# Attention scores two quarters at a time, one maximum over two PSUM banks

## The chip, the cores and the metric

The kernel runs on all 8 cores of one Trainium2 chip. Each core takes one of the 8 sequences of the batch, loads the same weights, and exchanges nothing with the others. The metric is device time of the slowest core in microseconds (us). Each core has a matrix engine (TensorE, PE), a vector engine (VectorE, DVE), an activation engine (ScalarE, ACT), GpSimd (POOL) and a queue for transfers (SyncE, SP). Every engine works through a list of its own in the order in which the kernel wrote it; semaphores are what holds one engine back for another.

## The reference, cut to what matters

The program is a filter (FSMN) on 512 tokens of width 128, six layers of local attention with a gated feed-forward block, and at the end a gated recurrence over the 512 tokens with a mixture of experts. The change lies in the attention, which for each of the six layers is:

```python
q, k, v = split(x @ Wqkv)                      # 16 heads of 64
q, k = l2norm(q) * qs, l2norm(k) * ksc         # then a rotation by position
sim = einsum('bhwie,bhwje->bhwij', bq, bk2) * 8.0   # windows of 32 tokens, the own and the one before
sim = where(mask, -max, sim)
attn = softmax(sim, -1)
out = einsum('bhwij,bhwje->bhwie', attn, bv2)
```

The softmax is computed as exp(rn * s - rn * max s) with the row sum beside it, then a reciprocal and a multiplication; rn is the inverse norm of the query.

## The kernel before, in words

`stage_layers` cuts the 512 tokens into 4 units of 128 tokens, so the 6 layers are 24 items. A software pipeline runs over steps: in step s, TensorE projects item s (queries and keys in four blocks `project_qk` 0 to 3, values in two blocks `project_v` of the step after), works on the scores of item s-1, on probabilities times values of item s-2 (`values`, in two halves), and on output projection, layer norm and feed-forward of item s-3 (`output`, `mean`, `variance`, `spread`, `gates`, `ups`, `ffn_output`). The order inside a step is written out by hand, once for each engine, at the end of the engine's function; nothing plans it at run time.

The 16 heads are handled in quarters q = 0 to 3 of four heads: quarters 0 and 1 are the even and the odd heads of the first eight, quarters 2 and 3 those of the last eight. The even heads lie on partitions 0 to 63 of `qT` and `kT`, the odd ones on 64 to 127. For a quarter TensorE adds the mask (line 605, a matmul with the identity over 128 rows), multiplies queries with keys (L608, four heads, two matmul instructions for each in the trace, on 64 rows), and, except in a layer's first unit, corrects the 32 first queries against the item before (L613 mask, L617 scores). The quarter's result fills one PSUM bank, `bankS[q % 2]`. VectorE then takes the maximum (`maximum`, L1077) and multiplies it by rn (`offset`, L1088); ScalarE runs four exponentials with row sums (`exponentials`, L796); VectorE inverts the sums (`invert`, L1096); VectorE (quarters 0, 1) or POOL (2, 3) multiplies (`normalise`, L481); TensorE transposes the probabilities (`turn_p`, L571), ScalarE copies them out (`copy_p`, L784). `scores` waits until the exponentials of the quarter that last used the bank are done.

What the prediction speaks of beside that: `copy_qk` (L775) copies transposed queries and keys out of PSUM; the four of a step are 0 to 3. `copy_o` (L807) copies the result of `values` out, half 0 and half 1; `output` (L652) waits for half 1 on TensorE. `square` (L759), `squares` (L1061) and `rotate` (L1030, L1036) treat the projected queries and keys. `ended` (L1163) adds the feed-forward result (`ffn_output`, L704) to x. `turn_p(3)` and `turn_qk(0)` reuse two PSUM banks in turn with the other transposes, so each waits for the copy of the transpose before the last. In a layer's last unit the weights of the next layer are split in two parts besides (L815 on ScalarE, L990 on VectorE).

TensorE's order in a step: `ffn_output`, `project_v` 0, `values` 1, `project_v` 1, scores 3, `output`, `project_qk` 0, `turn_qk` 1 and 2, `project_qk` 1, `mean`, `turn_p` 0 and 1, scores 0, `project_qk` 2, scores 1, `variance`, `turn_qk` 3, `values` 0, `turn_p` 2, `spread`, `turn_p` 3, `project_qk` 3, `turn_qk` 0, `gates`, `ups`, scores 2.

Of the kernel before, what the change touches and what calls it, by code (L numbers as in the profile page):

```python
# [8 lines left out]
ALU = mybir.AluOpType  # L9
# [5 lines left out]
P = 128  # L15
# [7 lines left out]
BANK = 512  # L23
# [323 lines left out]
def stage_layers(nc, ins, keep):  # L347
# [20 lines left out]
    with ExitStack() as ctx:  # L368
# [45 lines left out]
        bankS = [f.ps(f"bankS{i}", [P, BANK]) for i in range(2)]  # L414
# [59 lines left out]
        def weigh(eng, done, s, q, lag):  # L474

            i = item(s, lag)
            if i is None:
                return
            heads = slice(q * HQ, (q + 1) * HQ)
            eng.wait_ge(rsum_done, i * NQ + q + 1)  # L480
            eng.tensor_tensor(prob[:, heads, :], prob[:, heads, :], rsum[:, heads].unsqueeze(2).broadcast_to([P, HQ, P]),  # L481
                              ALU.mult).then_inc(done, 1)
# [50 lines left out]
        def _(pe):  # L533
# [58 lines left out]
            def scores(s, q, lag=LAG_S):  # L592
                i = item(s, lag)
                if i is None:
                    return
                u = i % UNITS

                for j in (0, 2) if q < 2 else (1, 3):
# [4 lines left out]
                bank = bankS[q % 2]  # L603
                rows = slice(q % 2 * DH, (q % 2 + 1) * DH)
                pe.matmul(bank[:, :], keep["ident16"][:, :], keep["mask"][:, min(u, 1), :], start=True, stop=False, skip_group_check=True)
                for k in range(HQ):
                    pair = q // 2 * HQ + k
                    last = pe.matmul(bank[:, k * P:(k + 1) * P], qT[rows, pair, :], kT[rows, pair, i % 2, :], start=False,  # L608
                                     stop=k == HQ - 1 and u == 0, skip_group_check=True)
                if u:  # L610

                    last_slots = lambda heads: heads.rearrange("p (k n) -> p k n", n=P)[:, :, LAST:P]
                    pe.matmul(last_slots(bank[0:WIN, :]), keep["ident16"][:, 0:WIN], last_slots(keep["mask"][:, 1, :]), start=True,  # L613
                              stop=False, skip_group_check=True)
                    for k in range(HQ):
                        pair = q // 2 * HQ + k
                        last = pe.matmul(bank[0:WIN, k * P + LAST:(k + 1) * P], qT[rows, pair, 0:WIN], kT[rows, pair, (i - 1) % 2, LAST:P],  # L617
                                         start=False, stop=k == HQ - 1, skip_group_check=True)
                last.then_inc(s_ps, 1)
# [87 lines left out]
            for s in steps():  # L707
# [5 lines left out]
                scores(s, 3, lag=LAG_S + 1)  # L713
# [17 lines left out]
                scores(s, 1)  # L731
# [16 lines left out]
                scores(s, 2)  # L748

        @block.scalar  # L750
        def _(act):
# [14 lines left out]
            def copy_qk(s, j, lag=LAG_S):  # L766
                i = item(s, lag)
                if i is None:
                    return
                src = copied(i, "t", j)  # L770

                need(act, s_ps, (i - 1) * NQ + 2 * (j % 2) + 2)
# [13 lines left out]
            def exponentials(s, q, lag=LAG_S):  # L786
                i = item(s, lag)
                if i is None:
                    return
                act.wait_ge(max_done, i * NQ + q + 1)  # L790
                if i:

                    act.wait_ge(t_ps, group("p", q, i - 1) + 1)
                for k in range(HQ):
                    place = q * HQ + k
                    last = act.activation(prob[:, place, :], bankS[q % 2][:, k * P:(k + 1) * P], ACT.Exp, bias=nmax[:, place:place + 1],  # L796
                                          scale=rn[:, i % 2, q // 2, 2 * k + q % 2:2 * k + q % 2 + 1], accum_out=psum[:, place:place + 1])
                last.then_inc(exp_done, 1)
# [57 lines left out]
            for s in steps():  # L856
# [5 lines left out]
                exponentials(s, 0, lag=LAG_S + 1)  # L862
                copy_qk(s, 3, lag=LAG_S + 1)
# [11 lines left out]
                exponentials(s, 1, lag=LAG_S + 1)  # L875
# [5 lines left out]
                exponentials(s, 2, lag=LAG_S + 1)  # L881
# [6 lines left out]
                exponentials(s, 3, lag=LAG_S + 1)  # L888
# [5 lines left out]
        def _(pool):  # L894
# [52 lines left out]
            for s in steps():  # L947
# [5 lines left out]
                add(s, 0)  # L953
                normalise(s, 3, lag=LAG_S + 1)
# [10 lines left out]
                normalise(s, 2)  # L965
# [21 lines left out]
        def _(dve):  # L987
# [82 lines left out]
            def maximum(s, q, lag=LAG_S):  # L1070
                i = item(s, lag)
                if i is None:
                    return
                n = i * NQ + q + 1
                heads = slice(q * HQ, (q + 1) * HQ)
                dve.wait_ge(s_ps, n)
                dve.tensor_reduce(smax[:, heads], bankS[q % 2][:, :].rearrange("p (h e) -> p h e", e=P), AX.X, ALU.max,  # L1077
                                  negate=True).then_inc(smax_done, 1)

            def offset(s, q, lag=LAG_S):  # L1080

                i = item(s, lag)
                if i is None:
                    return
                heads = slice(q * HQ, (q + 1) * HQ)
                dve.wait_ge(smax_done, i * NQ + q + 1)
                dve.wait_ge(rn_done, i * NQK + q // 2 + 1)
                dve.tensor_tensor(nmax[:, heads], smax[:, heads], rn[:, i % 2, q // 2, q % 2:HB:2], ALU.mult).then_inc(max_done, 1)  # L1088

            def invert(s, q, lag=LAG_S):  # L1090
                i = item(s, lag)
                if i is None:
                    return
                heads = slice(q * HQ, (q + 1) * HQ)
                dve.wait_ge(exp_done, i * NQ + q + 1)
                dve.reciprocal(rsum[:, heads], psum[:, heads]).then_inc(rsum_done, 1)  # L1096
# [81 lines left out]
            for s in steps():  # L1178
# [45 lines left out]
                maximum(s, 1)  # L1224
# [5 lines left out]
                offset(s, 1)  # L1230
# [869 lines left out]
```

## Time and profile before

| | |
|---|---|
| median of 3 runs | 1069.96 us (1069.29 to 1071.73) |
| profiled execution, its own time | 1072.86 us |
| its span on the slowest core (core 5) | 1071.0 us |
| spans of the 8 cores | 1065.7 to 1071.0 us |
| TensorE busy | 919.5 us, 86% |
| VectorE busy | 863.6 us, 81% |
| ScalarE busy | 670.6 us, 63% |
| POOL busy | 434.2 us, 41% |

The attention stage lies between about 72 us (first matmul of L605) and 672 us (last instruction of L1163) of the span; behind it runs the recurrence, which the change does not touch. In a row of the timeline the first number is the start in us from the start of the span, the second the time from there to the end of the last instruction of the row, then come engine, line, operation, output and inputs, and the number of instructions that the row merges. A matmul's end is modelled, and the next one starts before it, so the time that a group takes on TensorE is read from start to start.

### The profile page before, as it was taken

To read this page: it belongs to the slowest core of one execution; us is meant where nothing else is said; L and a number is where in the kernel's file an instruction comes from. 1 tells how busy PE (TensorE), PEld (TensorE's weight loads), DVE (VectorE), ACT (ScalarE), POOL (GpSimd) and SP (SyncE) were. 2 spreads that over 40 slices of the span, in tenths; PEclk is the share of its full clock that TensorE was granted. 3 is DMA by queue.
4 is the path that set the end of the run, shared out by engine and by line. 5 is a ranking of instruction groups with operands and counts; after the bars stand their busy time and mean duration, and the time that the engine had idled before them with its cause. 6 is when DMAs were issued, how large, how long until landed. Compare 5 with 4: busy or idle time off the path is not lost. (4 is left out here: it accounts for less than half of the span.)

```text
span 1071.0 us, 37844 instructions; the slowest of 8 cores (1065.7 to 1071.0 us)
## 1 busy us (share of the span) xinstructions
PE 919.5 (86%) x14714; PEld 735.7 (69%) x14714; DVE 863.6 (81%) x3554; ACT 670.6 (63%) x2474; POOL 434.2 (41%) x366
## 2 busy tenths in 40 slices
PE   7388999999999999999999886678878877778686
PEld 3156878878887887888788675566666666666563
DVE  7288888787788878787888722799999999999765
ACT  0136878877888888788888653455455455555433
POOL 0268677766766766677767602100000000000112
PEclk9669999989999999899999979655555555555589
DMA  3202011110201121020102000100000000000000
GB/s 107 70 10 75 21 53 28 60 53 12 76 11 54 23 73 52 12 75 12 53 14 78 11 1 1 29 5 4 3 5 4 4 4 5 4 4 5 3 0 10
DMA packets 16546, 30.10 MB, mean 28 GB/s; under 512 B 4056, under 2 KB 7408, under 8 KB 16368
## 3 DMA queue, kind: packets, MB, share of 16 engines
q1 hardware_dynamic: 16368, 27.68, 9.1%
q8 instruction: 117, 1.92, 0.7%
q14 instruction: 61, 0.50, 0.2%
HBM read 21.12 MB, written 0.26 MB: 20 GB/s over the span
## 5 line engine op out<-in xcount | busy, mean ns | idle before, releaser
L1754 DVE TENSOR_SCALAR sb_rec_scaled_w<-sb_keep_lru_w,sb_rec_state 128x128 f32<-128x128 f32 x1024 | 246.5, 281 | 1.6
L796 ACT ACTIVATE sb_lay_prob<-ps_lay_bankS,sb_lay_nmax,sb_lay_rn 128x128 f32<-128x128 f32 x384 | 171.6, 468 | 2.9 <-DVE sb_lay_nmax L1088 2.4
L541 PE MATMUL ps_lay_bankA<-sb_keep_wqkv,sb_lay_xs 128*128 128x512 f32 x432 | 143.0, 442 | 26.6 <-DVE sb_keep_wqkv L990 14.8
L912 POOL TENSOR_TENSOR sb_lay_rn<-sb_lay_floor,sb_keep_power 128x8 f32<-128x8 f32 x96 | 158.0, 1646 | 6.9 <-DVE sb_lay_floor L1068 4.5
L1800 DVE TENSOR_TENSOR_SCAN sb_rec_state<-sb_rec_factor,sb_rec_state 128x2 f32<-128x2 f32 x1024 | 143.7, 160 | 12.3 <-ACT sb_rec_factor L1660 4.4
L920 POOL TENSOR_TENSOR sb_lay_rot<-sb_lay_rot,sb_lay_rotb 128x512 f32<-128x512 f32 x96 | 123.4, 1286 | 31.7 <-DVE sb_lay_rotb L1036 31.7
L608 PE MATMUL ps_lay_bankS<-sb_lay_kT,sb_lay_qT 64*128 64x128 f32 x768 | 114.8, 291 | 0.0
L608 PEld LDWEIGHTS ps_lay_bankS<-sb_lay_kT,sb_lay_qT 64*128 64x128 f32 x768 | 96.0, 193 | 27.2 <-issue 27.2
L759 ACT ACTIVATE sb_lay_sq<-ps_lay_bankA 128x512 f32<-128x512 f32 x96 | 58.3, 608 | 73.5 <-PE ps_lay_bankA L541 73.5
L481 POOL TENSOR_TENSOR sb_lay_prob<-sb_lay_prob,sb_lay_rsum 128x512 f32<-128x512 f32 x48 | 50.4, 1050 | 132.5 <-DVE sb_lay_rsum L1096 132.5
L541 PEld LDWEIGHTS ps_lay_bankA<-sb_keep_wqkv,sb_lay_xs 128*128 128x128 f32 x432 | 74.5, 200 | 40.3 <-issue 15.1
L1447 PE MATMUL ps_keep_a0even<-sb_rec_factor,sb_rec_scaled_w 128*32 128x1 f32 x2040 | 72.5, 201 | 29.5 <-ACT sb_rec_factor L1660 6.4
L1447 PE MATMUL ps_keep_a0odd<-sb_rec_factor,sb_rec_scaled_w 128*32 128x1 f32 x2048 | 73.0, 202 | 26.1 <-DVE sb_rec_scaled_w L1754 4.8
L1660 ACT ACTIVATE sb_rec_factor<-ps_keep_a0even 128x1 f32<-128x1 f32 x256 | 43.8, 171 | 74.3 <-PE ps_keep_a0even L1447 74.2
L1660 ACT ACTIVATE sb_rec_factor<-ps_keep_a0odd 128x1 f32<-128x1 f32 x256 | 43.8, 171 | 71.3 <-PE ps_keep_a0odd L1447 71.1
L1447 PEld LDWEIGHTS ps_keep_a0even<-sb_rec_factor,sb_rec_scaled_w 128*32 128x32 f32 x2040 | 51.5, 140 | 52.1 <-DVE sb_rec_scaled_w L1754 30.8
L1447 PEld LDWEIGHTS ps_keep_a0odd<-sb_rec_factor,sb_rec_scaled_w 128*32 128x32 f32 x2048 | 52.0, 141 | 48.4 <-DVE sb_rec_scaled_w L1754 33.3
L796 ACT ACTIVATION_READ_ACCUMULATOR sb_lay_prob<-ps_lay_bankS,sb_lay_nmax,sb_lay_rn 128x1 f32 x384 | 82.0, 214 | 0.0
L1077 DVE TENSOR_REDUCE sb_lay_smax<-ps_lay_bankS 128x4 f32<-128x512 f32 x96 | 65.1, 678 | 19.6 <-PE ps_lay_bankS L617 15.7
L1447 PE MATMUL ps_rec_a1odd<-sb_rec_factor,sb_rec_scaled_w 128*32 128x1 f32 x2048 | 72.3, 200 | 4.7 <-ACT sb_rec_factor L1660 4.4
L1447 PE MATMUL ps_rec_a1even<-sb_rec_factor,sb_rec_scaled_w 128*32 128x1 f32 x2040 | 72.1, 201 | 0.9 <-ACT sb_rec_factor L1660 0.5
L1730 POOL TENSOR_TENSOR sb_rec_base<-sb_keep_x,sb_keep_xn 128x256 f32<-128x256 f32 x2 | 1.7, 837 | 175.1 <-DVE sb_rec_state L1800 175.1
(348 smaller groups left out, 2231.7 us busy)
## 6 DMA issues: line engine op xcount, KB each, us to landing
sb_keep_wraw<-att_wqkv SPq DMA_DIRECT2D x36, 256.0 KB, 6.7
sb_lay_vmix<-sb_lay_vtok SPq DMA_DIRECT2D x48, 128.0 KB, 2.3
sb_lay_wo<-att_wo SPq DMA_DIRECT2D x6, 512.0 KB, 4.8
sb_lay_w<-ffn_w SPq DMA_DIRECT2D x6, 384.0 KB, 5.1
sb_keep_wraw<-moe_w SPq DMA_DIRECT2D x6, 256.0 KB, 4.5
sb_lay_w<-ffn_w SPq DMA_DIRECT2D x6, 192.0 KB, 4.9
sb_lay_scale<-att_scale SPq DMA_DIRECT2D x6, 128.0 KB, 5.9
sb_keep_lru_w<-lru_w SPq DMA_DIRECT2D x1, 576.0 KB, 7.5
```

The costliest lines, as they stand in the source:

```text
L481: eng.tensor_tensor(prob[:, heads, :], prob[:, heads, :], rsum[:, heads].unsqueeze(2).broadcast_to([P, HQ, P]), ALU.mult).then_inc(done, 1)
L541: last = pe.matmul(bank[:, :], xs[a][:, i % 2, :], wqkv[c][:, j, :], start=(n == 0), stop=(n == 2))
L608: last = pe.matmul(bank[:, k * P:(k + 1) * P], qT[rows, pair, :], kT[rows, pair, i % 2, :], start=False, stop=k == HQ - 1 and u == 0, skip ...
L759: act.activation(sq[:, j % 2, :], bankA[j % 2][:, :], ACT.Square).then_inc(sq_done, 1)
L796: last = act.activation(prob[:, place, :], bankS[q % 2][:, k * P:(k + 1) * P], ACT.Exp, bias=nmax[:, place:place + 1], scale=rn[:, i % 2, ...
L912: pool.tensor_tensor(rn[:, i % 2, j, :], floor[:, i % 2, j, :], keep["power"][:, 0:1].broadcast_to([P, HB]), ALU.pow).then_inc(rn_done, 1)
L920: pool.tensor_tensor(rot[:, i % 2, j, :], rot[:, i % 2, j, :], rotb[:, j % 2, :], ALU.add).then_inc(added, 1)
L1077: dve.tensor_reduce(smax[:, heads], bankS[q % 2][:, :].rearrange("p (h e) -> p h e", e=P), AX.X, ALU.max, negate=True).then_inc(smax_done, 1)
L1447: last = pe.matmul(out[m:m + COLS, :], weights[:, m:m + COLS], src, start=start, stop=stop, skip_group_check=True)
L1660: act.activation(factor[n][:, 1, t:t + 1], column(n, t), ACT.Sigmoid, scale=-1.0).then_inc(kept_scaled[n], 1)
L1754: dve.tensor_scalar(scaled_w[n][:, t % 2, :], w[:, W_HF[n], :], v[n][:, t:t + 1], None, ALU.mult).then_inc(kept_scaled[n], 1)
L1800: dve.tensor_tensor_scan(state[n][:, BEFORE:TO, t + 1], factor[n][:, :, t], state[n][:, V:TO + 1, t], 0.0, ALU.mult, ALU.add).then_inc(v_d ...
```

## The change

The two PSUM banks of scores become one tensor of two banks. `scores` and `maximum`, `offset`, `invert` now work on a group g of two quarters (g = 0 is quarters 0 and 1, g = 1 is 2 and 3): TensorE writes both masks, then the heads in turn, even into the first bank and odd into the second; VectorE takes one maximum over both banks. Exponentials and normalisation still go by quarters, but all of them wait for the group. The hand-written orders change with it:

```diff
-            bankS = [f.ps(f"bankS{i}", [P, BANK]) for i in range(2)]
+            bankS = f.ps("bankS", [P, 2, BANK])
...
-            def scores(s, q, lag=LAG_S):
+            def scores(s, g, lag=LAG_S):
...
-                need(pe, exp_done, i * NQ + q - 1)
+                need(pe, exp_done, i * NQ + 2 * g)
...
+                for par in range(2):
+                    pe.matmul(bankS[:, par, :], keep["ident16"][:, :], keep["mask"][:, min(u, 1), :], start=True, stop=False,
+                              skip_group_check=True)
                 for k in range(HQ):
-                    pair = q // 2 * HQ + k
-                    last = pe.matmul(bank[:, k * P:(k + 1) * P], qT[rows, pair, :], kT[rows, pair, i % 2, :], start=False,
-                                     stop=k == HQ - 1 and u == 0, skip_group_check=True)
+                    for par in range(2):
+                        last = pe.matmul(bankS[:, par, k * P:(k + 1) * P], qT[rows[par], g * HQ + k, :],
+                                         kT[rows[par], g * HQ + k, i % 2, :], start=False, stop=k == HQ - 1 and u == 0,
+                                         skip_group_check=True)
...   (the correction of the first 32 queries in the same way)

TensorE, order of a step:
                 project_v(s, 1, lag=1)
-                scores(s, 3, lag=LAG_S + 1)
                 output(s)
...
                 scores(s, 0)
                 project_qk(s, 2)
-                scores(s, 1)
                 variance(s)
...
                 ups(s)
-                scores(s, 2)
+                scores(s, 1)

ScalarE, order of a step:
                 square(s, 2, lag=1)
                 exponentials(s, 0, lag=LAG_S + 1)
+                exponentials(s, 1, lag=LAG_S + 1)
                 copy_qk(s, 3, lag=LAG_S + 1)
                 copy_o(s, 0, lag=LAG_AV + 1)
                 copy_p(s, 2, lag=LAG_AV + 1)
                 affine, gelu 0 to 2
                 square(s, 3, lag=1)
                 copy_p(s, 3, lag=LAG_AV + 1)
-                exponentials(s, 1, lag=LAG_S + 1)
+                exponentials(s, 2, lag=LAG_S + 1)
                 copy_o(s, 1, lag=LAG_AV + 1)
                 copy_qk(s, 0)
-                exponentials(s, 2, lag=LAG_S + 1)
+                exponentials(s, 3, lag=LAG_S + 1)
                 square(s, 0)
                 copy_qk(s, 1)
                 copy_qk(s, 2)
-                exponentials(s, 3, lag=LAG_S + 1)

VectorE, order of a step:
-                invert(s, 0, lag=LAG_S + 1)
-                maximum(s, 2, lag=LAG_S + 1)
+                maximum(s, 1, lag=LAG_S + 1)
                 squares(s, 3, lag=1)
-                invert(s, 1, lag=LAG_S + 1)
-                offset(s, 2, lag=LAG_S + 1)
+                offset(s, 1, lag=LAG_S + 1)
                 shift_unit, copy_v 0, copy_v 1
-                maximum(s, 3, lag=LAG_S + 1)
-                invert(s, 2, lag=LAG_S + 1)
                 floors(s, 3, lag=1)
-                offset(s, 3, lag=LAG_S + 1)
                 attended(s)
                 normalise 0, 1
+                invert(s, 1, lag=LAG_S + 1)
                 rotate(s, 0)
                 centre(s)
                 squares(s, 0)
                 maximum(s, 0)
+                offset(s, 0)
                 squares(s, 1)
-                invert(s, 3, lag=LAG_S + 1)
-                offset(s, 0)
                 floors(s, 0)
                 rotate(s, 1)
                 epsilon, diagonal, squares 2, floors 1
-                maximum(s, 1)
                 scaling(s)
                 rotate(s, 2)
-                offset(s, 1)
+                invert(s, 0)
                 hidden 0, 1, floors 2, hidden 2
                 ended(s)
                 rotate(s, 3)

POOL, order of a step:
                 add(s, 0)
+                normalise(s, 2, lag=LAG_S + 1)
                 normalise(s, 3, lag=LAG_S + 1)
                 ln_root, root 0, add 1, root 1, add 2, root 2, norm 2, add 3
-                normalise(s, 2)
```

In the ScalarE, VectorE and POOL parts the lines that name several calls stand for the unchanged ones between.

## Rows read from the trace of the kernel before

**Rows 1.** The page's slices: TensorE busy in tenths, and its granted clock.
```profile
PE   7388999999999999999999886678878877778686
PEclk9669999989999999899999979655555555555589
```
**Rows 2.** Timeline of TensorE, one step of a middle layer.
```profile
302.07 0.93 PE L541 MATMUL ps_lay_bankA<-sb_keep_wqkv,sb_lay_xs 128*128 128x512 f32 x3
...
303.93 0.38 PE L605 MATMUL ps_lay_bankS<-sb_keep_mask,sb_keep_ident 128*128 128x512 bf16 x1
...
306.66 0.39 PE L605 MATMUL ps_lay_bankS<-sb_keep_mask,sb_keep_ident 128*128 128x512 bf16 x1
306.98 1.16 PE L608 MATMUL ps_lay_bankS<-sb_lay_kT,sb_lay_qT 64*128 64x128 f32 x8
308.06 0.23 PE L613 MATMUL ps_lay_bankS<-sb_keep_mask,sb_keep_ident 128*32 128x128 bf16 x1
308.22 0.44 PE L617 MATMUL ps_lay_bankS<-sb_lay_kT,sb_lay_qT 64*32 64x32 f32 x8
308.59 0.38 PE L667 MATMUL ps_lay_bankW<-sb_keep_mean,sb_lay_ysq 128*128 128x1 f32 x2
...
309.40 0.39 PE L638 MATMUL ps_lay_bankO<-sb_lay_pT,sb_lay_vtok 128*64 128x96 f32 x4
...
310.67 0.66 PE L571 MATMUL ps_keep_a0even<-sb_keep_ident,sb_lay_prob 128*128 128x128 f32 x4
...
311.38 0.60 PE L571 MATMUL ps_keep_a0odd<-sb_keep_ident,sb_lay_prob 128*128 128x128 f32 x4
...
314.29 0.38 PE L605 MATMUL ps_lay_bankS<-sb_keep_mask,sb_keep_ident 128*128 128x512 bf16 x1
...
316.21 0.94 PE L704 MATMUL ps_lay_bankW<-sb_lay_h,sb_lay_w 128*128 128x128 f32 x6
...
321.76 2.05 PE L652 MATMUL ps_lay_bankW<-sb_lay_oT,sb_lay_wo 128*128 128x128 f32 x16
...
325.14 0.93 PE L541 MATMUL ps_lay_bankA<-sb_keep_wqkv,sb_lay_xs 128*128 128x512 f32 x3
```
**Rows 3.** Timeline of VectorE: the same instruction, one layer apart each time.
```profile
219.39 0.35 DVE L1163 SCALAR_TENSOR_TENSOR sb_keep_x<-ps_lay_bankW,sb_lay_vec,sb_lay_xa 128x128 f32<-128x128 f32 x1 [0.20 <-PE ps_lay_bankW L704]
...
317.18 0.35 DVE L1163 SCALAR_TENSOR_TENSOR sb_keep_x<-ps_lay_bankW,sb_lay_vec,sb_lay_xa 128x128 f32<-128x128 f32 x1 [0.19 <-PE ps_lay_bankW L704]
...
410.32 0.35 DVE L1163 SCALAR_TENSOR_TENSOR sb_keep_x<-ps_lay_bankW,sb_lay_vec,sb_lay_xa 128x128 f32<-128x128 f32 x1 [0.20 <-PE ps_lay_bankW L704]
```
**Rows 4.** Timeline of VectorE in the step of rows 2.
```profile
318.79 0.66 DVE L1077 TENSOR_REDUCE sb_lay_smax<-ps_lay_bankS 128x4 f32<-128x512 f32 x1
319.37 0.68 DVE L1061 TENSOR_REDUCE sb_lay_ss<-sb_lay_sq 128x8 f32<-128x512 f32 x1
...
320.05 0.13 DVE L1088 TENSOR_TENSOR sb_lay_nmax<-sb_lay_smax,sb_lay_rn 128x4 f32<-128x4 f32 x1
```
**Rows 5.** Timeline of ScalarE in the same step.
```profile
307.82 0.53 ACT L796 ACTIVATE sb_lay_prob<-ps_lay_bankS,sb_lay_nmax,sb_lay_rn 128x128 f32<-128x128 f32 x1
...
309.56 0.68 ACT L775 ACTIVATE sb_lay_kT<-ps_keep_a0odd 128x512 f32<-128x512 f32 x1
...
316.99 0.46 ACT L796 ACTIVATE sb_lay_prob<-ps_lay_bankS,sb_lay_nmax,sb_lay_rn 128x128 f32<-128x128 f32 x1
...
319.14 0.60 ACT L807 ACTIVATE sb_lay_oT<-ps_lay_bankO 128x512 f32<-128x512 f32 x1 [0.28 <-PE ps_lay_bankO L639]
```
**Rows 6.** Windows: length, busy by engine (instructions), TensorE clock, DMA share, GB/s.
```profile
231.00:234.00 3.00, 2.17 (x20) 1.62 (x19) 3.00 (x7) 0.19 (x2) 1.11 (x2) 1.00 0.23 75
234.00:244.00 10.00, 10.00 (x69) 8.18 (x69) 5.32 (x16) 5.88 (x17) 7.05 (x6) 0.51 0.00 0
...
647.00:650.50 3.50, 0.77 (x4) 0.59 (x4) 0.60 (x4) 3.24 (x12) 0.89 (x1) 1.00 0.00 0
650.80:654.00 3.20, 3.20 (x38) 3.13 (x35) 0.57 (x2) 0.69 (x2) 0.88 (x2) 0.50 0.00 0
```

More of the change, by code:

```diff
@@ L596, in scores @@
                 u = i % UNITS
-                for j in (0, 2) if q < 2 else (1, 3):
+                for j in (g, 2 + g):
                     pe.wait_ge(t_out, group("t", j, i) + 1)
-                need(pe, exp_done, i * NQ + q - 1)
+                need(pe, exp_done, i * NQ + 2 * g)
                 if i == 0:
                     pe.wait_ge(keep["const_in"], 32)
-                bank = bankS[q % 2]
-                rows = slice(q % 2 * DH, (q % 2 + 1) * DH)
-                pe.matmul(bank[:, :], keep["ident16"][:, :], keep["mask"][:, min(u, 1), :], start=True, stop=False, skip_group_check=True)
+                rows = [slice(par * DH, (par + 1) * DH) for par in range(2)]
@@ L610, in scores @@
                 if u:
                     last_slots = lambda heads: heads.rearrange("p (k n) -> p k n", n=P)[:, :, LAST:P]
-                    pe.matmul(last_slots(bank[0:WIN, :]), keep["ident16"][:, 0:WIN], last_slots(keep["mask"][:, 1, :]), start=True,
-                              stop=False, skip_group_check=True)
+                    for par in range(2):
+                        pe.matmul(last_slots(bankS[0:WIN, par, :]), keep["ident16"][:, 0:WIN], last_slots(keep["mask"][:, 1, :]),
+                                  start=True, stop=False, skip_group_check=True)
@@ L615, in scores @@
                     for k in range(HQ):
-                        pair = q // 2 * HQ + k
-                        last = pe.matmul(bank[0:WIN, k * P + LAST:(k + 1) * P], qT[rows, pair, 0:WIN], kT[rows, pair, (i - 1) % 2, LAST:P],
-                                         start=False, stop=k == HQ - 1, skip_group_check=True)
+                        for par in range(2):
+                            last = pe.matmul(bankS[0:WIN, par, k * P + LAST:(k + 1) * P], qT[rows[par], g * HQ + k, 0:WIN],
+                                             kT[rows[par], g * HQ + k, (i - 1) % 2, LAST:P], start=False, stop=k == HQ - 1,
+                                             skip_group_check=True)
@@ L795, in exponentials @@
                     place = q * HQ + k
-                    last = act.activation(prob[:, place, :], bankS[q % 2][:, k * P:(k + 1) * P], ACT.Exp, bias=nmax[:, place:place + 1],
+                    last = act.activation(prob[:, place, :], bankS[:, q % 2, k * P:(k + 1) * P], ACT.Exp, bias=nmax[:, place:place + 1],
                                           scale=rn[:, i % 2, q // 2, 2 * k + q % 2:2 * k + q % 2 + 1], accum_out=psum[:, place:place + 1])
@@ L1073, in maximum, with offset @@
                     return
[L1074 to L1077, printed above, removed]
+                dve.wait_ge(s_ps, i * 2 + g + 1)
+                dve.tensor_reduce(smax[:, g * 2 * HQ:(g + 1) * 2 * HQ], bankS[:, :, :].rearrange("p b (h e) -> p (b h) e", e=P), AX.X, ALU.max,
                                   negate=True).then_inc(smax_done, 1)
-            def offset(s, q, lag=LAG_S):
+            def offset(s, g, lag=LAG_S):
                 i = item(s, lag)
@@ L1084, in offset, with invert @@
                     return
[L1085 to L1090, printed above, removed]
+                both = lambda t: t[:, g * 2 * HQ:(g + 1) * 2 * HQ].rearrange("p (b k) -> p b k", b=2)
+                dve.wait_ge(smax_done, i * 2 + g + 1)
+                dve.wait_ge(rn_done, i * NQK + g + 1)
+                dve.tensor_tensor(both(nmax), both(smax), rn[:, i % 2, g, :].rearrange("p (k b) -> p b k", b=2), ALU.mult).then_inc(max_done, 1)
+            def invert(s, g, lag=LAG_S):
                 i = item(s, lag)
@@ L1093, in invert @@
                     return
-                heads = slice(q * HQ, (q + 1) * HQ)
-                dve.wait_ge(exp_done, i * NQ + q + 1)
+                heads = slice(g * 2 * HQ, (g + 1) * 2 * HQ)
+                dve.wait_ge(exp_done, i * NQ + 2 * g + 2)
                 dve.reciprocal(rsum[:, heads], psum[:, heads]).then_inc(rsum_done, 1)
```

8 lines of the change are left out of this document (4 added, 4 removed).

## The prediction

> **What bounds the kernel now.** I read the slices of the page first: in the attention stage TensorE is busy nine tenths in nearly every slice, and its granted clock is near full [rows 1]. Modelled ends make a busy TensorE an unsafe sign, so I took the timeline of one step and read it from start to start [rows 2]. Projection 1 of one item starts at 302.07 and that of the next at 325.14: a step is 23.07 us, and the groups in between stand shoulder to shoulder. So before the change TensorE's own list paces the step, and the other engines wait for it (VectorE waits 0.19 to 0.20 us for L704 even in front of `ended` [rows 3]). A layer takes 93.14 us (317.18 to 410.32) where nothing disturbs it; the one before took 97.79 us (219.39 to 317.18) [rows 3]. In that one TensorE ran 10 us at half its clock, 0.51, after a stretch of 3 us in which it was busy for 2.17 only [rows 6]. One fall of the clock of that length thus costs 4.65 us.
>
> **What the change gives TensorE.** A quarter of scores costs 1.93 us from start to start: 0.32 for the mask (306.66 to 306.98), 1.08 for the eight matmuls of L608, 0.16 for L613 and 0.37 for L617 (to 308.59) [rows 2]; four of them 7.7 us, a third of the step. The new group does two quarters. The second mask costs at most another 0.32; as no change to 64 rows stands between the two, I take 0.26, so 0.58 for both. The eight matmuls of the even heads and the eight of the odd ones use different halves of the array. The trace of before has no such pair for rows; it has one for columns: `values` runs 32 matmuls of 64 columns, even and odd heads on different column halves, in 1.27 us (309.40 to 310.67), 0.04 us each, where the eight of L608, all on one half, take 0.135 us each and the small L617 ones 0.046 [rows 2]. So the 16 matmuls cost between 1.08 us (halves at once) and 2.0 us (one after the other, less one start); I take 1.25, nearer to the row for columns. The corrections: 0.22 for both L613, 0.37 to 0.65 for the L617 ones, taken as 0.4. A group is 2.4 us, between 2.2 and 3.45, and a step loses 7.7 - 4.8 = 2.9 us of TensorE's list: 20.2 instead of 23.07. If TensorE still paced, 21 full steps would bring 61 us.
>
> The Trainium skill, TensorE: Matmul & The Clock Gate, Part 3 on packing small matmuls, says that matmuls in different row groups run at the same time. By that rule the group would cost 2.2, and the step's list 19.8 us; the trace of before can't show it for rows.
>
> **What the new order makes late.** Two banks now hold one group, so group 1 can't be scored before the exponentials of both quarters of group 0 are through, and on each engine the orders put work between. I follow one turn of the item from row to row.
>
> From the start of group 0 to the start of group 1. TensorE 2.4; VectorE starts 0.1 later. The maximum of 512 costs a slot of 0.58 (318.79 to 319.37) [rows 4]; over 1024 it lies between 1.1 and 1.3, I take 1.2. Offset 0.13 and two handovers of 0.05 [rows 4]: ScalarE can start at 3.95. Four exponentials take 1.74 (307.82 to 309.56) [rows 5], so eight take 3.47, without a gap, to 7.4. Before, `copy_qk` 3 stood behind four; now it stands behind eight and is done at 8.1 (0.6 to 0.68 [rows 5]). `turn_p` 3 waits for that copy's bank. Then TensorE has 2.91 us (311.38 to 314.29) to group 1 [rows 2], which starts at 11.0. TensorE's own list there would be 2.4 + 6.5 = 8.9 (308.59 to 314.29 is 5.7, and `project_qk` 2 adds 306.66 - 303.93 - 1.93 = 0.8 [rows 2]): 2.1 us of waiting. Part of that is hidden under a second wait of the same place: `spread` needs `diagonal`, which now stands on VectorE behind the long maximum, two reductions and a rotation; it comes at about 7, before `turn_p` 3.
>
> From the end of group 1 to `output`. `ffn_output` starts at once; VectorE's `ended` starts 0.97 after it (316.21, 317.18) and the row of the maximum stands 1.61 later (318.79), with the rotation between [rows 2 to 4]. One inversion of 0.08 goes. So the maximum of group 1 starts 2.5 after the end of group 1, takes 1.2, and `squares` 3 0.6 more (as the slot of the maximum's row) before the offset: 4.4. In the kernel before, the exponentials in the slot ahead of `copy_o` 1 were those of quarter 1, scored long ago; they started at 316.99, 0.8 after `ffn_output` [rows 5]. Now the slot holds quarter 2: it starts at 4.45, is through at 6.2, and `copy_o` 1 (0.60) behind it ends at 6.8. `output` waits for that copy. TensorE's list between is `ffn_output`, two projections of values and `values` 1, 3.62 (321.76 - 316.21 = 5.55, less 1.93 for the old quarter 3) [rows 2]. So TensorE stands still for 3.2 us in one piece, once a step, and what is queued behind `output` (projection 0, transposes, projection 1) waits too.
>
> From `output` to the next group 0: 3.38 (321.76 to 325.14) and 1.86 (302.07 to 303.93), 5.24 us, where no wait is new: the exponentials of quarter 3 need 1.74 of ScalarE beside it, and the normalisation of quarters 2 and 3 on POOL stands behind `add` 0 with time to spare.
>
> The turn: 11.0 + 2.4 + 6.8 + 5.25 = 25.45 us against 23.07. A layer's first unit saves 1.2 of it (no L613, L617): 24.25. Four units: 100.6 us against 93.14, +7.5 a layer. The weights of the next layer fall into time that VectorE and ScalarE now have, so I add nothing for them (before, they stopped TensorE for some 3 us a layer: four steps of 23.07 less the 2.1 that a first unit saves are 90.2, the layer takes 93.14; without the cover that would come on top, 16 in all). From step 3 or so to the last item some 21 steps are in this turn: 5.25 layers, +39 us. Waiting for `invert` and fewer small VectorE instructions changes nothing, as VectorE idles in front of `ended` and of both maxima.
>
> The Trainium skill says in TensorEngine Tiling (Array Packing), PSUM Bottleneck, that tiling speeds up TensorE but not the emptying of PSUM; that rule speaks against this change, and the turn above is its form here.
>
> **The clock.** With 3.2 us of standstill in one piece and 2.1 in another per step, TensorE looks more often like it did in front of the two falls shown: busy 2.17 of 3 us, and 0.77 of 3.5 us [rows 6]. A fall can be short (3.2 us at 0.50 [rows 6], which costs up to half of that, 1.6 to 1.7) or long (4.65). I take one short fall a step, 21 x 1.7 = 36 us, and take back the two falls that 21 steps had before, 9 us. Ends: none (0), and a long one each step (98).
>
> Sum against the profiled execution: 1072.9 + 39 - 9 + 36 = 1139; that run lies 2.9 us above the median, so 1136 us.
>
> **The rivals.**
> A, the turn without falls, or with the few of before: 1136 - 36 = 1100. For it: the clock stayed at full through many slices with small gaps [rows 1]. Against: no gap there was as long as 3.2 us.
> B, the halves of the array do not overlap for rows (the change then does not do what it says): a group is 3.45, each turn has it twice, +2.1 x 21 = 44 us: 1180. For it: no row shows it for rows.
> C, long or double falls each step: 1100 + 98 = 1198. For it: the ten microseconds at 0.51 began after a gap of under 1 us [rows 6].
> D, faster: `output` is not late. Place: the exponentials ahead of `copy_o` 1. It decides if they are through 3.6 us after the end of group 1, and not 6.2 as I have it; that needs maximum and offset in front of `ended` and the rotation in time, not behind. Then the step is TensorE's 20.2 plus the 2.1 at `turn_p` 3 at most, 20.2 to 22.3: -1 to -2.9 x 21, with the falls gone, 1072.9 - 9 - 21 to - 61, about 1030. For it: TensorE has 2.9 us a step less to do, so whatever of the turn I have put in series by mistake turns into a gain. Against: the order on VectorE and ScalarE is fixed, and its durations are all in rows.
>
> **How the numbers follow.** My forecast has 0.38, A 0.22, B 0.15, C 0.10, D 0.12; 0.03 is left for a change within 0.2%, about what a measurement of this kernel can tell from none (losses of the turn equal to the gains). Faster 0.12, same 0.03, slower 0.85. The range holds my forecast, A and B, and reaches the edge of C: 1078 to 1200. Left out are D and what lies above 1200, together 0.2. The forecast's own range is 1115 to 1160.
>
> **What would show it.** Right: in a middle layer TensorE waits for ScalarE's `copy_o` 1 (L807) about 3 us in front of L652 in every step; the exponentials of the slot ahead wait for the offset; a wait of 1 to 2 us in front of `turn_p` 3 or `spread`; `ended` to `ended` 25 us or more; granted clock well under 0.98 in the stage. The overlap of the halves shows in 16 matmuls of L608 within some 1.3 us. Wrong: L652 directly behind `project_v` 1, or a step under 23 us; then D holds. A step of 27 us at full clock would be B.

## The result and the profile after

The changed kernel takes 1162.4 us (median, 1161.9 to 1188.0) against 1070.3 us before: 1.086 times as long, with a 95% interval of 1.084 to 1.088. (In the run at 1188.0 one die ran at a lower clock, a slow state that every kernel falls into now and then, and only undisturbed runs enter the ratios.) The prediction was 1136 us, range 1078 to 1200.

The page of the changed kernel first: busy time, TensorE in slices, its granted clock, and the costliest idle time that it lists.

```profile
PE 899.6 (78%) x14714; PEld 723.5 (62%) x14714; DVE 838.7 (72%) x3410; ACT 666.6 (57%) x2474; POOL 432.6 (37%) x366
...
PE   7378788878887878778878887667887887777686
...
PEclk9568889888888898889888988955555555555579
...
L798 ACT ACTIVATE sb_lay_prob<-ps_lay_bankS,sb_lay_nmax,sb_lay_rn 128x128 f32<-128x128 f32 x384 | 171.9, 473 | 104.1 <-DVE sb_lay_nmax L1088 104.1
```

TensorE works less than before, and all the same the program is longer: in the attention stage its slices go from nine tenths to seven and eight, and the clock is mostly at eight tenths [rows 1]. The exponentials (L798, L796 before) waited 104.1 us for the offset; before, 2.4 us. From the first `ended` (L1163) to the one 20 steps on, both profiles taken on their slowest core, it is 475.0 us before and 567.1 us after: 23.75 and 28.36 us a step. That difference, 92 us, is the loss; outside these 20 steps the rest adds up to -2 us (the start +3, the last three steps -7, from the last `ended` to the end +1), so nothing moved in the recurrence.

One step of a middle layer on TensorE, as in [rows 2]; start, duration, engine, line, and in brackets idle time and what ended it:

```profile
314.47 0.38 PE L664 MATMUL ps_lay_bankW<-sb_lay_xs,sb_keep_mean 128*128 128x128 f32 x2
...
315.56 0.59 PE L605 MATMUL ps_lay_bankS<-sb_keep_mask,sb_keep_ident 128*128 128x512 bf16 x2
316.08 1.16 PE L609 MATMUL ps_lay_bankS<-sb_lay_kT,sb_lay_qT 64*128 64x128 f32 x16
317.18 0.28 PE L616 MATMUL ps_lay_bankS<-sb_keep_mask,sb_keep_ident 128*32 128x128 bf16 x2
317.39 0.44 PE L620 MATMUL ps_lay_bankS<-sb_lay_kT,sb_lay_qT 64*32 64x32 f32 x16
317.76 0.96 PE L541 MATMUL ps_lay_bankA<-sb_keep_wqkv,sb_lay_xs 128*128 128x512 f32 x3
...
322.32 0.49 PE L678 MATMUL ps_lay_bankW<-sb_lay_diag,sb_keep_ones 128*128 128x128 f32 x2 [1.12 <-DVE sb_lay_diag L1136]
323.63 1.02 PE L571 MATMUL ps_keep_a0odd<-sb_keep_ident,sb_lay_prob 128*128 128x128 f32 x4 [0.82 <-ACT sb_lay_kT L777]
324.30 1.63 PE L541 MATMUL ps_lay_bankA<-sb_keep_wqkv,sb_lay_xs 128*128 128x512 f32 x3
...
328.18 0.59 PE L605 MATMUL ps_lay_bankS<-sb_keep_mask,sb_keep_ident 128*128 128x512 bf16 x2
...
330.39 0.94 PE L708 MATMUL ps_lay_bankW<-sb_lay_h,sb_lay_w 128*128 128x128 f32 x6
...
337.27 3.65 PE L656 MATMUL ps_lay_bankW<-sb_lay_oT,sb_lay_wo 128*128 128x128 f32 x16 [3.09 <-issue]
...
344.12 0.59 PE L605 MATMUL ps_lay_bankS<-sb_keep_mask,sb_keep_ident 128*128 128x512 bf16 x2
```

Three things are to be read here. A group is 2.20 us (315.56 to 317.76), and its 16 matmuls take 1.10 us (316.08 to 317.18), as long as eight took before (1.08). There are two standstills: 1.12 and 0.82 us in front of `spread` and `turn_p` 3, and some 3 us in front of `output` (L656, called "issue" because the semaphore wait stands by itself in TensorE's list). And in this step, right behind each of them, the same work takes nearly twice as long: `project_qk` 3 at 324.30 lasts 1.63 instead of 0.93 us, `output` 3.65 instead of 2.05. In other steps the clock fell at only one of the two places.

What the standstill at `output` waits for stands one step earlier on VectorE and ScalarE (there `ffn_output` starts at 301.84 and `output` at 308.72):

```profile
302.81 0.35 DVE L1163 SCALAR_TENSOR_TENSOR sb_keep_x<-ps_lay_bankW,sb_lay_vec,sb_lay_xa 128x128 f32<-128x128 f32 x1 [1.45 <-PE ps_lay_bankW L708]
...
304.34 1.21 DVE L1077 TENSOR_REDUCE sb_lay_smax<-ps_lay_bankS 128x8 f32<-128x1024 f32 x1
305.47 0.67 DVE L1063 TENSOR_REDUCE sb_lay_ss<-sb_lay_sq 128x8 f32<-128x512 f32 x1
306.06 0.15 DVE L1088 TENSOR_TENSOR sb_lay_nmax<-sb_lay_smax,sb_lay_rn 128x8 f32<-128x8 f32 x1
...
306.25 0.46 ACT L798 ACTIVATE sb_lay_prob<-ps_lay_bankS,sb_lay_nmax,sb_lay_rn 128x128 f32<-128x128 f32 x1 [3.55 <-DVE sb_lay_nmax L1088]
...
308.01 0.60 ACT L809 ACTIVATE sb_lay_oT<-ps_lay_bankO 128x512 f32<-128x512 f32 x1
...
308.72 2.53 PE L656 MATMUL ps_lay_bankW<-sb_lay_oT,sb_lay_wo 128*128 128x128 f32 x16 [3.09 <-issue]
```

The chain reads downwards: `ended`, (rotation), maximum, `squares` 3, offset, four exponentials, `copy_o` 1, `output`. ScalarE idled 3.55 us ahead of it.

A layer's last step has something that the others have not. On VectorE, POOL and TensorE:

```profile
358.30 0.35 DVE L1163 SCALAR_TENSOR_TENSOR sb_keep_x<-ps_lay_bankW,sb_lay_vec,sb_lay_xa 128x128 f32<-128x128 f32 x1 [0.63 <-PE ps_lay_bankW L708]
...
361.55 2.04 DVE L1088 TENSOR_TENSOR sb_lay_nmax<-sb_lay_smax,sb_lay_rn 128x8 f32<-128x8 f32 x1
363.51 0.46 DVE L1013 CAST sb_lay_xs<-sb_keep_x 64x128 fp32r<-64x128 f32 x2
...
361.23 2.34 POOL L901 TENSOR_TENSOR sb_lay_tab<-sb_keep_table,sb_lay_scale 128x1024 f32<-128x1024 f32 x1
...
366.09 3.75 PE L656 MATMUL ps_lay_bankW<-sb_lay_oT,sb_lay_wo 128*128 128x128 f32 x16 [4.96 <-issue]
```

The offset of group 1, 0.15 us in the step above, takes 2.04 here and ends (363.59) when POOL's table for the next layer does (363.57). It stands in the chain to `output`, which waits 4.96 us instead of 3.09.

The windows over the stretches of the step at 315 to 344 (columns as in [rows 6]); the last but one is the stage of the changed kernel, the last that of the kernel before:

```profile
323.90:327.30 3.40, 3.40 (x16) 3.00 (x15) 0.60 (x3) 2.22 (x4) 3.40 (x3) 0.52 0.00 0
327.50:334.00 6.50, 6.50 (x88) 5.05 (x86) 3.58 (x9) 3.14 (x6) 3.75 (x4) 1.00 0.01 3
334.00:337.00 3.00, 0.18 (x1) 0.00 (x0) 2.87 (x9) 2.19 (x9) 0.33 (x1) 1.00 0.01 3
337.40:340.40 3.00, 3.00 (x15) 3.00 (x16) 0.00 (x0) 2.03 (x9) 2.67 (x2) 0.50 0.38 87
130.00:600.00 470.00, 373.93 (x3553) 312.70 (x3551) 308.26 (x769) 317.23 (x897) 276.37 (x217) 0.88 0.13 37
...
130.00:600.00 470.00, 460.45 (x4286) 381.15 (x4285) 385.98 (x1037) 385.19 (x1078) 333.52 (x263) 0.98 0.15 43
```

In 327.5 to 334 TensorE has full clock, in 334 to 337 it stands still, in 337.4 to 340.4 it runs at 0.50. Counted over those 20 steps, the clock fell 31 times after the change and 2 times before; 126 and 20 us were spent at half. At half clock at most half of that time is lost: 63 us after the change is an upper bound for what its falls cost, an estimate.

### The profile page after: what moved, and what is told of

It is laid out like the page before. It is cut to its first block and busy times, and to the rows that moved or that the text cites. A ratio compares the mean times of both kernels' runs of the same rounds, so it can differ in the third digit from the quotient of the medians.

```text
span 1160.8 us, 37603 instructions; the slowest of 8 cores (1151.5 to 1160.8 us)
## 1 busy us (share of the span) xinstructions
PE 899.6 (78%) x14714; PEld 723.5 (62%) x14714; DVE 838.7 (72%) x3410; ACT 666.6 (57%) x2474; POOL 432.6 (37%) x366
## 5 line engine op out<-in xcount | busy, mean ns | idle before, releaser
L798 ACT ACTIVATE sb_lay_prob<-ps_lay_bankS,sb_lay_nmax,sb_lay_rn 128x128 f32<-128x128 f32 x384 | 171.9, 473 | 104.1 <-DVE sb_lay_nmax L1088 104.1
L541 PE MATMUL ps_lay_bankA<-sb_keep_wqkv,sb_lay_xs 128*128 128x512 f32 x432 | 159.8, 486 | 21.7 <-DVE sb_keep_wqkv L992 13.8
L656 PE MATMUL ps_lay_bankW<-sb_lay_oT,sb_lay_wo 128*128 128x128 f32 x384 | 76.9, 382 | 77.6 <-issue 75.6
L656 PEld LDWEIGHTS ps_lay_bankW<-sb_lay_oT,sb_lay_wo 128*128 128x128 f32 x384 | 71.4, 287 | 86.4 <-issue 86.4
L541 PEld LDWEIGHTS ps_lay_bankA<-sb_keep_wqkv,sb_lay_xs 128*128 128x128 f32 x432 | 84.2, 224 | 36.9 <-issue 14.3
L1077 DVE TENSOR_REDUCE sb_lay_smax<-ps_lay_bankS 128x8 f32<-128x1024 f32 x48 | 58.6, 1220 | 36.3 <-PE ps_lay_bankS L620 28.9
L798 ACT ACTIVATION_READ_ACCUMULATOR sb_lay_prob<-ps_lay_bankS,sb_lay_nmax,sb_lay_rn 128x1 f32 x384 | 84.0, 219 | 0.0
L1038 DVE TENSOR_TENSOR sb_lay_rotb<-ps_lay_bankA,sb_lay_tab 128x256 f32<-128x256 f32 x192 | 71.4, 413 | 0.0
L1154 DVE SCALAR_TENSOR_TENSOR sb_lay_h<-ps_lay_bankO,sb_lay_vec,sb_lay_gl 128x128 f32<-128x128 f32 x72 | 22.4, 345 | 65.6 <-PE ps_lay_bankO L698 63.4
```

Source lines behind the costliest of these rows:

```text
L541: last = pe.matmul(bank[:, :], xs[a][:, i % 2, :], wqkv[c][:, j, :], start=(n == 0), stop=(n == 2))
L656: last = pe.matmul(psWO, wo[:, l % 2, p, :], oT[:, p, :], start=(p == 0), stop=(p == NPAIR - 1))
L798: last = act.activation(prob[:, place, :], bankS[:, q % 2, k * P:(k + 1) * P], ACT.Exp, bias=nmax[:, place:place + 1], scale=rn[:, i % 2, ...
L1038: last = dve.tensor_tensor(rotb[:, j % 2, :].rearrange("p (h e) -> p h e", e=DH)[:, :, a:a + H2], part[:, :, c:c + H2], sin, ALU.mult)
L1077: dve.tensor_reduce(smax[:, g * 2 * HQ:(g + 1) * 2 * HQ], bankS[:, :, :].rearrange("p b (h e) -> p (b h) e", e=P), AX.X, ALU.max, negate=T ...
```

## The experiments

**Does the alternation make the halves of the array work at once, and does TensorE's time lie on the path?** All even heads first, then all odd:

```diff
-                for k in range(HQ):
-                    for par in range(2):
+                for par in range(2):
+                    for k in range(HQ):
                         last = pe.matmul(bankS[:, par, k * P:(k + 1) * P], ...
```
(and the same in the correction).

> The changed kernel, but in each group all even heads are multiplied first and then all odd ones, in L609 and L620; everything else stays. If the two halves of the array work at once in the changed kernel (16 matmuls of L609 in 1.10 us there), here they follow one another: 16 in about 2.0 us, L620 0.25 more, a group 1.15 longer, and as both groups lie in the turn, 2.3 x 21 = 48 us more than the changed kernel: 1205 to 1215 us. If TensorE's time were hidden in its own waiting, nothing: 1162. If only the fewer changes between 128 and 64 rows made the groups short, 16 matmuls take 1.1 us here too and the time stays at 1162.

1185.4 us (1.107 of the kernel before, 1.105 to 1.109): 23 us more than the changed kernel, half of the 48 that were expected. Its timeline of TensorE:

```profile
321.89 0.60 PE L605 MATMUL ps_lay_bankS<-sb_keep_mask,sb_keep_ident 128*128 128x512 bf16 x2
322.41 1.71 PE L609 MATMUL ps_lay_bankS<-sb_lay_kT,sb_lay_qT 64*128 64x128 f32 x16
324.05 0.28 PE L616 MATMUL ps_lay_bankS<-sb_keep_mask,sb_keep_ident 128*32 128x128 bf16 x2
```

The 16 matmuls take 1.64 us, 0.54 more than in turn, but less than the 2.0 that eight and eight in series would. The single starts inside that row show why: most are some 0.11 us apart, but the sixth (322.965) comes 6 ns after the fifth (322.959), and two more pairs are 4 ns apart; so where the two runs of heads meet, they overlap in part. That is 0.7 us a group with the correction, 1.4 a step, 29 us in 21 steps, and 23 were measured (the clock fell 23 times instead of 31 in 20 steps). So the overlap is real, alternating is what makes it complete, and TensorE's time in the groups does lie on the path.

**What do the falls of the clock cost?** Thrown-away matmuls where TensorE stands still:

```diff
+                fill(s, 12, x_ffn, 0)
                 output(s)
...
                 turn_p(s, 2)
+                fill(s, 4, var_done, 1)
                 ...
                 spread(s)
```
`fill` runs that many 128x128 matmuls of two constants into the quarter of `bankW` that `ffn_output` uses later. So that it writes there only when nobody reads that bank, it waits first: for `ended`, and the four also for `epsilon` on VectorE.

> The changed kernel with matmuls added whose result is thrown away (128x128 f32 into a free quarter of a bank): 12 in front of the wait of output (L656), 4 in front of spread, some 2.6 and 0.9 us at full clock, in the places where TensorE stands still; all other waits and all orders stay. Theory: of the 4.6 us that a step is longer than before the change (28.4 against 23.8 on average), about 3.3 are two falls of the clock. Filled, the fall at output goes, the one at spread may stay in some steps; a step comes to 25.1 to 26.8 us: 1093 to 1128 us. Rival: the falls lie in waiting time and cost nothing: 1162 or, if the added matmuls stand in the way themselves, more.

1120.5 us (1.046, 1.041 to 1.050): 42 us less for 16 matmuls a step more. The window over the same stretch, and the filled place:

```profile
130.00:600.00 470.00, 428.06 (x4484) 370.08 (x4519) 357.83 (x850) 345.37 (x987) 307.09 (x241) 1.00 0.13 38
...
313.25 2.84 PE L653 MATMUL ps_lay_bankW<-sb_keep_ident,sb_keep_mean 128*128 128x128 f32 x24
316.49 2.02 PE L665 MATMUL ps_lay_bankW<-sb_lay_oT,sb_lay_wo 128*128 128x128 f32 x16 [0.40 <-issue]
```

The clock is 1.00, it fell once in 20 steps, and `output` takes 2.02 again. A step of a layer's middle is 25.65 us. Over the 20 steps from the first `ended` it is 516.9 us against 567.1 of the changed kernel, 50 us less; the whole program wins 42, because its last three steps are 8 us longer. (A part of the waits in front of `spread` and `turn_p` 3 is still there.) The added matmuls can only cost time themselves, so 50 us is a lower bound for what the clock costs in these steps, and with the bound above it lies between 50 and 63. The 92 us of the loss so divide into 51 for the longer turn, 50 for the clock, and 9 back for the two falls of before. The rival, that falls in waiting time cost nothing, is out.

**Is it the place of the maximum?** On VectorE, maximum and offset of group 1 ahead of `ended`:

```diff
                 next_weights(s, (0, 1))
+                maximum(s, 1)
+                offset(s, 1)
                 ended(s)
                 rotate(s, 3)
...   (next step)
-                maximum(s, 1, lag=LAG_S + 1)
                 squares(s, 3, lag=1)
-                offset(s, 1, lag=LAG_S + 1)
```

> The changed kernel, but on VectorE maximum and offset of group 1 stand in front of ended and rotate 3 instead of behind them. Theory (the wait of output is the chain maximum, offset, exponentials 2, copy_o 1 behind ended and the rotation): the offset is through 1.5 us after the end of group 1 instead of 4.4, output starts at about 4.0 after it instead of 6.9, and the fall of the clock there goes too: a step loses 2.9 + 1.65 = 4.5 us, 1162 - 21 x 4.5 = about 1068 us. Rival (the two-bank grouping itself, scores waiting for both quarters' exponentials, costs the time wherever the maximum stands): within 10 us of 1162.

1088.3 us (1.016, 1.014 to 1.019): 74 us less than the changed kernel, by moving two instructions; 20 less than expected. The undisturbed step is 23.4 us, but several have 24.5 to 25.9: the first standstill is still there and the clock fell 12 times in 20 steps; and a layer's last step has 27.8. The grouping itself is therefore not what costs most of the time: of the 92 us some 17 are left here.

**Is it the place of copy_o 1?** On ScalarE only:

```diff
                 copy_p(s, 3, lag=LAG_AV + 1)
-                exponentials(s, 2, lag=LAG_S + 1)
                 copy_o(s, 1, lag=LAG_AV + 1)
+                exponentials(s, 2, lag=LAG_S + 1)
```

> The changed kernel, but on ScalarE copy_o 1 stands in front of exponentials 2 instead of behind them. Theory: output no longer waits (starts 3.6 us after the end of group 1), but exponentials 2 and 3 and the copies of turned queries and keys behind them now reach TensorE late in front of turn_p 0 and 1: about 2.2 us of standstill there instead of 3.2, a step shorter by 1.5, and by 3.2 if the clock no longer falls there: 1095 to 1130 us. Rival (the position of copy_o 1 alone makes the loss): output's 3.2 us and the fall go in full, 4.9 x 21, about 1060 us.

1087.5 us (1.015, 1.012 to 1.018), 75 less, better than the range given (1095 to 1130) and short of the rival's 1060. A step at the end of a layer on TensorE:

```profile
322.72 0.94 PE L708 MATMUL ps_lay_bankW<-sb_lay_h,sb_lay_w 128*128 128x128 f32 x6
...
326.36 2.02 PE L656 MATMUL ps_lay_bankW<-sb_lay_oT,sb_lay_wo 128*128 128x128 f32 x16
330.85 0.93 PE L541 MATMUL ps_lay_bankA<-sb_keep_wqkv,sb_lay_xs 128*128 128x512 f32 x3 [2.47 <-DVE sb_lay_xs L1016]
...
335.30 0.63 PE L571 MATMUL ps_keep_a0odd<-sb_keep_ident,sb_lay_prob 128*128 128x128 f32 x4 [1.72 <-ACT sb_lay_qT L777]
```

`output` starts 3.64 us after `ffn_output`, its own list's time; 6.88 in the changed kernel. The wait has moved to `turn_p` 0 (1.72 us behind ScalarE's copies), as the theory had it, and at a layer's end to projection 0 (2.47 us, behind VectorE's split of x), which it did not name. The step is 24.2 us and the clock fell once in 20 steps: with no standstill of 3 us left, the falls went all at once, which I had given as the better end only.

**The first standstill alone:**

```diff
ScalarE
                 exponentials(s, 0, lag=LAG_S + 1)
-                exponentials(s, 1, lag=LAG_S + 1)
                 copy_qk 3, copy_o 0, copy_p 2, affine
+                exponentials(s, 1, lag=LAG_S + 1)
VectorE (except in the two steps that prepare the recurrence)
                 offset(s, 0)
+                epsilon(s)
                 squares(s, 1)
                 floors(s, 0)
+                diagonal(s)
                 rotate(s, 1)
-                epsilon(s), diagonal(s)
+                scaling(s)
                 squares(s, 2)
                 floors(s, 1)
-                scaling(s)
```

> The changed kernel with only the first standstill of a step mended, between the groups: ScalarE runs copy_qk 3, copy_o 0, copy_p 2 and affine between exponentials 0 and 1, VectorE runs epsilon and diagonal ahead of squares 1 and rotate 1, and scaling ahead of squares 2. Group 0 to group 1 should fall from 12.6 us (with its fall of the clock) to about 9.3; feed-forward output then waits 0.4 for hidden, because the exponentials of quarter 1 stand ahead of gelu. 21 x 2.9 = 61 us less than the changed kernel: about 1100 us. Rival (the standstill at output takes up whatever is gained ahead of it): 1150 to 1162.

1120.7 us (1.045, 1.040 to 1.049), 42 less; 61 expected. Group 0 to group 1 fell from 12.6 to 9.4 us, as worked out, so the theory of that piece holds. `ffn_output` to `output` is still 6.9 us, and the clock fell 18 times in 20 steps and stood at half for 96 us, against 126: it took back a part of the gain.

**Both standstills**, e3 and e5 together, and e4 with e5:

> Both repairs: e3 (maximum and offset of group 1 ahead of ended) and e5. By the turn: group 0 to 1 about 9.3, group 2.2, 0.4 for hidden, to output 4.1, from there 5.2: 21.2 us a step where no weights are split, against 23.07 before the change; the steps with weights come out at about 23 (ScalarE and VectorE have 20 us of work in them). About 1025 us, faster than before the change by some 4%. Rival (TensorE is no longer what paces and ScalarE's and VectorE's lists stand in each other's way): 1060 to 1075, no gain over the kernel before.

> The repair of the first standstill (e5) together with copy_o 1 ahead of exponentials 2 (e4), maximum 1 where the change has it. e4 had a step of 24.2 us with 11.0 from group 0 to group 1; 9.3 to 9.7 in its place saves 1.3 to 1.7 a step: 1087 - 32 = about 1055 us. Rival: the wait moves on to turn_p 0, where e4 already stood still for 1.3 to 2 us, and nothing is gained: 1087.

1060.0 us (0.989, 0.985 to 0.992) and 1057.1 us (0.987, 0.982 to 0.991): both faster than the kernel before, e7 as expected (1055), e6 by 1% instead of 4%, 35 us off and at the edge of what its rival gave (1060 to 1075). The undisturbed step of e6 is 21.66 us, where 21.2 was worked out, and the two steps with weights are 23.0 to 23.2 and 25.8, where about 23 was. The last step's timeline on VectorE and POOL:

```profile
314.53 3.24 DVE L1013 CAST sb_lay_xs<-sb_keep_x 64x128 fp32r<-64x128 f32 x2
...
314.09 1.28 POOL L922 TENSOR_TENSOR sb_lay_rot<-sb_lay_rot,sb_lay_rotb 128x512 f32<-128x512 f32 x1 [1.62 <-DVE sb_lay_rotb L1038]
315.33 2.35 POOL L901 TENSOR_TENSOR sb_lay_tab<-sb_keep_table,sb_lay_scale 128x1024 f32<-128x1024 f32 x1
```

The two casts take 1.19 us in the other steps of this kernel. Here they last 3.24 us and end (317.77) as POOL's table does (317.68).

**The table moved** from behind `add` 3 to behind `normalise` 3, where VectorE reads from PSUM: on e6, on e7, and on the kernel before.

> e6 with POOL's table for the next layer (L901, 2.35 us, once a layer) moved from behind add 3 to behind normalise 3. In e6 the step at a layer's end takes 25.8 us against 21.7, and in it VectorE's two casts (L1013) take 3.24 us instead of 0.46: they end when POOL's table and add end. Theory: the casts wait for POOL, projection 0 waits for them; moved to where VectorE reads PSUM, the table costs nothing, the step loses up to 2.4 us, 5 times: 1060 - 12 = about 1048 us. Rival: the weights of the next layer (six splits on VectorE and ScalarE) set that step: no change, 1060.

> e7 with the same move of POOL's table. Same theory: 1057 - 8 to 12 = 1045 to 1049 us; rival: 1057.

> The kernel before the change with only that move of POOL's table. There the table falls on the copies of L1113 (2.69 us instead of 0.47, once a layer), and TensorE stands still for 0.8 us at L664's counterpart L660 and some more behind. Theory: 1.5 to 2.5 us a layer, and perhaps the two falls of the clock that follow (4.65 each): 1071 less 8 to 20, 1051 to 1063 us. Rival: the splits of weights set that step too: 1068 to 1071.

e8 1050.4 us (0.982, 0.980 to 0.984), the fastest of all: the casts there take 1.19 us again, the layer's last step fell from 25.8 to 23.4 us, as worked out, and the step that now holds the table rose from 23.0 to 24.4. That is 6 us in the 20 steps, with one fall of the clock where e6 had 5; the rest of the 10 us came in the last three steps. e9 1063.3 us (0.994, 0.991 to 0.996), not faster than e7 (1045 to 1049 was expected) but 6 us slower: there the step with the table rose from 23.1 to between 24.9 and 25.8 us, more than the next one won, and the clock fell 6 times in 20 steps instead of 3. e10 1059.5 us (0.989, 0.987 to 0.991): 12 us less by moving one instruction of the kernel before, as expected; its layers' last steps are 23.62 instead of 25.69 or 30.29, the step that now holds the table rose from 23.07 to 24.26, and no fall is left (clock 1.00 from 130 to 600 us). The two falls alone had cost 9 us. So 12 of the 21 us of e8's lead over the kernel before could be had without the change, and the change, with its orders mended, brings 9 us besides. Whether other orders would also make the kernel before faster was not tried.

**What the overlap is worth where the turn is short:**

> e8 (both standstills repaired, table moved) with the heads apart as in e1: all even heads, then all odd ones. What is the overlap of the two halves of the array worth where the turn is short? In e1 the 16 matmuls took 1.64 us instead of 1.09, the corrections 0.52 instead of 0.37: 0.7 a group. Theory: both groups lie in the turn, 1.4 us a step, 21 x 1.4 = 29 us: about 1079 us, slower than the kernel before. Rival (in e8 ScalarE or VectorE paces and TensorE has slack): within 5 us of 1050.

1066.8 us (0.996, 0.994 to 0.998): 16 us slower than e8, between the two theories (29 and under 5). Of a layer's four steps those of 21.65 and 23.4 us stay as they were; the second one of 21.68 rises to 23.5 and that with the table from 24.4 to between 25.3 and 26.0. So TensorE's time in the groups lies on the path in two steps of four. Without the overlap e8 would be slower than e10 (1059.5), the kernel before with the same table.

## Why the prediction held, point by point

The direction and the mechanism held. The size held only in part: 1162 lies inside the range of 1078 to 1200, but 2 us above the forecast's own, narrower range of 1115 to 1160, and two terms of the sum were too small.

- **TensorE paced the kernel before.** Held; after the change the list is shorter (899.6 us busy) and the time longer.
- **A group costs 2.4 us, between 2.2 and 3.45.** It costs 2.20: the halves overlap completely, and I had priced them by the row for columns, 0.2 too dear for each group, 0.15 of it in the 16 matmuls. The rule of the Trainium skill (TensorE: Matmul & The Clock Gate, Part 3) would have given 2.2; this trace and e1 agree with it. This term made the forecast some 8 us too long. Rival B is out.
- **The wait at `output`: 6.8 us after the end of group 1.** Measured 6.88, with 3.09 of standstill (3.2 forecast). e3 and e4 show the two places of the chain; mending either wins 74 to 75 us, falls of the clock included.
- **Group 0 to group 1: 11.0 us.** Measured 12.62, of which the clock makes about 1.6; `spread` waited 1.12 for `diagonal` and `turn_p` 3 another 0.82 for the copy, 1.9 in all where 2.1 was forecast, but in two pieces that both count; I had one hidden under the other.
- **The turn without falls: 25.45 us.** The filled kernel has 25.65, with its added work. Held, but by two errors that cancel: with 2.2 for a group the rows give 25.05. Group 0 to group 1 takes 11.36 us in the filled kernel and 10.98 in e4, which has the same wait and no filling, so 0.4 of the 0.6 is the filling's own.
- **The weights at a layer's end are covered.** This is a step that missed. I added nothing for a layer's end. The layer's last step has 27.76 us in the filled kernel, 2.1 more than the others: 5 x 2.1 = 11 us. 1.9 of it stands between `ffn_output` and `output` (8.77 instead of 6.87 us) and is the offset beside POOL's table (2.04 us instead of 0.15, in each of the five layer ends); the casts behind it take 0.46 as always. That the table stretches an instruction of VectorE stood in the trace of before: there it was the copies of L1113, and in e6, where the offset comes earlier, it is the casts. The table was moved in e6, e7 and the kernel before, not in the changed kernel itself.
- **One short fall of the clock a step, 36 us.** The kind was right, the number was too small: 31 falls in 20 steps. The filled kernel puts their price at 50 us at least; with its own 0.4 us a step it is 50 + 20 x 0.4 = 58 us, an estimate. Both A (no falls, 1100) and C (a long one in each step, 1198) are out.
- **The sum.** It had +39 for the turn, -9 for the falls of before and +36 for the new ones, 66 us. Over the 20 steps the traces have +51, -9 and +50 (where the filling's own work stands in the first of the three, and belongs to the last), and -2 outside them: 90 us, the difference of the two spans. The group that was too dear hid 8 us of what was missing.
- **The rule that speaks against the change** (the Trainium skill, TensorEngine Tiling (Array Packing), PSUM Bottleneck: tiling speeds up TensorE, not the emptying of PSUM) was the right one to weigh: TensorE's list fell by 3.3 us a step and what reads the banks became the turn. It is not a law of the change, though. e6 to e9 keep the tiling and are faster than before; the order of what empties the banks decided.
- **Rival D, faster.** Its condition, the offset ahead of `ended`, is e3; that alone gives 1088, not 1030. Only with the first standstill mended as well, and the table moved, is it 1050.

What stays open: how the 50 to 63 us of the clock divide between the two standstills of a step. Filling only one of them was not tried. With only the first left (e3) the clock fell 12 times in 20 steps and was at half for 48 us, with only the second (e5) 18 times and 96 us, against 31 and 126 with both.

## What to carry to other kernels

A change that shortens the list of the engine that paces must be followed once round the whole turn: add up start to start from a result to the next use of its buffer, on the engines between, with everything that stands in their lists ahead of it. If that sum is longer than the shortened list, the change loses, and the remedy is an order, not an instruction: here moving two instructions was worth 74 us. The same look at the kernel before was worth 12. A standstill of TensorE costs its own time and then again, because the clock behind it is half; and a step that comes once in a layer wants its own look.

## What the runs showed of the hardware

- After a standstill of 3.09 us TensorE's granted clock was 0.50 for some 3 us (337.4 to 340.4); over 20 steps it fell 31 times. With pieces up to 2.47 us (e4) it fell once in 20 steps, though e4 has the 1.12 and 0.80 us in front of `spread` and `turn_p` 3 as well. Adding matmuls whose result nobody uses made the program 42 us shorter.
- Matmuls on partitions 0 to 63 and 64 to 127, into different banks, start 6 to 7 ns apart and run at once; issued as two runs of eight they still overlap where the runs meet (1.64 us for 16, against 1.10 in turn).
- One reduction over 128x1024 in two banks takes 1.21 us with a slot of 1.13 (304.34 to 305.47), two over 512 take slots of 0.58 each [rows 4]: one instruction in place of two gains next to nothing.
- Small instructions of VectorE that read and write only SBUF ended when POOL's 128x1024 multiplication did: the offset on 128x8 took 2.04 us instead of 0.15 (changed kernel), two casts 3.24 instead of 1.19 (e6), two copies 2.69 instead of 0.60 (kernel before). With POOL's operation moved (e8), the casts took 1.19 again.
